# Input stage of sequence 0: next tile projected amid the inner sums; K = 128 in the product step; Wout loaded behind the x tiles

## What was changed

Four edits. (1) POOL loads Wout only behind the x tiles, on a semaphore of its own; `ld_small` counts to 64. (2) PE projects tile k+1 between the two halves of the inner sums of tile k-1, instead of tile k at the head of step k; `st` is now read from the SBUF copy `xy_s`, so the projection waits for `v_pj` alone. (3) `early` becomes 3 with the score weights still in step 1, and `y0` moves from step 6 to step 7; SP's store of `y0` moves one tile back. (4) The matmuls from `gte_s` take 128 rows in the product step (the rows without meaning are zero in `mg_s` and the identity), and L542 takes 65 rows like L540.

```diff
-    mg_s = sbt("mg_s", [97, ME], BF16)
+    mg_s = sbt("mg_s", [128, ME], BF16)
...
-    early = 2
+    early = 3
...
-            if t == 4:
+            if t == 5:
                 e.wait_ge(S["v_y0"], 3)
...
-        e.dma_start(out=wx_s[0:FM, 0:D], in_=wout_l).then_inc(S["ld_small"], 16)
-        e.dma_start(out=wx_s[FM:2 * FM, 0:D], in_=wout_l).then_inc(S["ld_small"], 16)
         for n in others[1::2]:
             e.sem_clear(S[n])
         e.sem_inc(go, 1)
         e.wait_ge(go, 2)
         for t in range(1, NT):
             xn_load(0, t, 0, 4)
+        e.dma_start(out=wx_s[0:FM, 0:D], in_=wout_l).then_inc(S["ld_wout"], 16)
+        e.dma_start(out=wx_s[FM:2 * FM, 0:D], in_=wout_l).then_inc(S["ld_wout"], 16)
...
-                mm = e.matmul(banks[b // 2][:, c0 + NA:c0 + NW], g[0:FM, :],
-                              eyeb_s[0:FM, 0:FM], start=True, stop=True)
+                mm = e.matmul(banks[b // 2][:, c0 + NA:c0 + NW], g,
+                              eyeb_s[0:65, 0:FM], start=True, stop=True)
...
         def phase_a():
+            def project_next(t):
+                e.wait_ge(S["s_xt"], 2 * (t + 1))
+                e.wait_ge(S["v_xt"], 2 * (t + 1))
+                e.wait_ge(S["v_pj"], 2 * t)
+                if t == 0:
+                    e.wait_ge(S["v_win"], 1)
+                    e.wait_ge(S["ld_small"], 64)
+                project_tile(t, pb[0:2], NX if t < early else NA)
+
             turn(0)
+            project_next(0)
             for k in range(NT + 3):
-                if k < NT:
-                    e.wait_ge(S["s_xt"], 2 * (k + 1))
-                    e.wait_ge(S["v_xt"], 2 * (k + 1))
-                    e.wait_ge(S["v_pj"], 2 * k)
-                    if k == 0:
-                        e.wait_ge(S["v_win"], 1)
-                        e.wait_ge(S["ld_small"], 96)
-                    if k > 0:
-                        e.wait_ge(S["v_st"], k)
-                    project_tile(k, pb[0:2], NX if k < early else NA)
                 if 0 <= k - 1 < NT:
                     ffn_in(k - 1)
...
                 if 0 <= k - 1 < NT:
-                    ffn_sum(k - 1, 0, FI)
-                if k == early - 1:
+                    ffn_sum(k - 1, 0, FI // 2)
+                if k + 1 < NT:
+                    project_next(k + 1)
+                if 0 <= k - 1 < NT:
+                    ffn_sum(k - 1, FI // 2, FI)
+                if k == 1:
                     score_weights()
-                if k == 6:
+                if k == 7:
                     e.wait_ge(S["ld_wtT"], 16)
                     e.wait_ge(S["v_pj"], 2 * (k + 1))
-                    e.wait_ge(S["v_st"], k + 1)
...
-            e.wait_ge(S["ld_small"], 96)
+            e.wait_ge(S["ld_wout"], 32)
...
                 if v == 1:
-                    e.matmul(ext, gte_s[0:97, blk(4 * k + b)], mg_s[:, D:ME], start=False,
+                    e.matmul(ext, gte_s[:, blk(4 * k + b)], mg_s[:, D:ME], start=False,
                              stop=True)
                     c0 = 2 * NX + (b % 2) * FM
-                    e.matmul(pb[4 + b // 2][:, c0:c0 + FM], gte_s[0:FM, blk(4 * k + b)],
-                             eyeb_s[0:FM, 0:FM], start=True, stop=True)
-                e.matmul(out[:], gte_s[0:97, blk(4 * k + b)], mg_s[:, half(v)],
+                    e.matmul(pb[4 + b // 2][:, c0:c0 + FM], gte_s[:, blk(4 * k + b)],
+                             eyeb_s[:, 0:FM], start=True, stop=True)
+                e.matmul(out[:], gte_s[:, blk(4 * k + b)], mg_s[:, half(v)],
                          start=False, stop=True).then_inc(S["p_mm"], 1)
...
-        e.memset(gte_s[64:96, :], 0.0)
-        e.memset(mg_s[64:96, :], 0.0)
+        e.memset(gte_s[64:128, :], 0.0)
+        e.memset(mg_s[64:128, :], 0.0)
...
                     e.wait_ge(S["p_tr"], st_free[p])
-                    e.tensor_tensor(out=st_view(p),
-                                    in0=of_block(psum[:, 0:2], NA, 0, FM).rearrange(
-                                        "p h b n -> p h b n"),
+                    e.wait_ge(S["v_pj"], 2 * k + 2)
+                    e.tensor_tensor(out=st_view(p), in0=four(xy_s[:, k % 4, :, 0:FM]),
```

More of the change, by code:

```diff
@@ L153, in build_in @@
     names = ["ld_eye", "ld_small", "v_pad", "ld_cols", "ld_set", "ld_win",
-             "ld_wqf", "ld_wtT",
+             "ld_wqf", "ld_wout", "ld_wtT",
              "p_late", "p_xt", "s_xt", "v_xt", "ld_wq", "ld_wk", "ld_wkT", "ld_wt", "ld_wqc", "d_wqc",
@@ L470, in score_weights @@
             e.wait_ge(S["v_const"], 1)
-            e.wait_ge(S["s_sT"], early - 1)
+            e.wait_ge(S["s_sT"], 1)
             for c in range(NCH):
@@ L498, in score_weights @@
                 for c in range(NCH):
-                    mm = e.matmul(pb[6][:, 384 + b * H:384 + (b + 1) * H],
+                    mm = e.matmul(pb[6][:, 256 + b * H:256 + (b + 1) * H],
                                   xT_s[:, b // 4, c, blk(b % 4)], wa_s[:, c, NX:NA],
@@ L951, in score_weights @@
             e.tensor_add(hc_s[:, 0:1], pb[6][0:H, 256:257], hb_s[:, 0:1])
-            e.wait_ge(S["p_dg"], FI * (early - 1))
+            e.wait_ge(S["p_dg"], FI)
             for v in range(2):
@@ L974, in score_weights @@
             e.tensor_copy(out=xs_s[:, 0:4 * early, 2:NS],
-                          in_=pb[6][:, 384:384 + 4 * early * H].rearrange(
+                          in_=pb[6][:, 256:256 + 4 * early * H].rearrange(
                               "p (b h) -> p b h", h=H)).then_inc(S["v_weff"], 1)
```

## What the kernel has to compute

```python
x = x + 0.5 * ffn(layernorm(x))
x = x + attn(layernorm(x))
x = x + 0.5 * ffn(layernorm(x))

# ffn: M = 64 channels, each with its own small network of 16 inner units
s = x @ Win + bin_                                   # (tokens, 64)
h = relu(s[..., None] * W1 + b1)                     # (tokens, 64, 16)
g = einsum('btmh,mh->btm', h, W2) + b2               # (tokens, 64)
out = g @ Wout + bout

# attn (additive attention, 16 heads)
q = x @ Wq + bq;  k = x @ Wk + bk
pooled_q = sum_s softmax_s((q @ Wqa + bqa) / 8) * q
qk = k * pooled_q
pooled_k = sum_s softmax_s((qk @ Wka + bka) / 8) * qk
out = (pooled_k * q) @ Wt + bt + q
```

## The kernel as it stood

| | us |
|---|---|
| median of 3 runs | 929.56 (929.23 to 930.34) |
| the profiled execution | 930.09 |
| its span on the slowest core (core 6) | 928.5 |
| spans of all cores | 922.8 to 928.5 |
| PE busy | 714.9 (77%) |
| DVE busy | 497.0 (54%) |
| ACT busy | 334.2 (36%) |

### One profiled run, no edit

The page is one execution under the profiler, slowest core; times in us unless marked ns, Lnnn a source line. Parts: engine busy times, 40 slices in busy tenths (PEclk is TensorE's granted clock), DMA queues, the critical chain, the costliest instruction groups (busy, mean ns, idle before and its releaser), DMA issues.

```text
span 928.5 us, 16434 instructions; the slowest of 8 cores (922.8 to 928.5 us)
## 1 busy us (share of the span) xinstructions
PE 714.9 (77%) x5240; PEld 394.2 (42%) x5298; DVE 497.0 (54%) x1373; ACT 334.2 (36%) x666; POOL 39.1 (4%) x62
## 2 busy tenths in 40 slices
PE   0258788756679999999999555457589999999984
PEld 0245556432334545545555233132334555555541
DVE  0463765633342356767877655423332456777776
ACT  0462764221202133446566454312111133333331
POOL 1110000000000000101011010000000000000000
PEclk9996776755579999999999676565689999999995
DMA  8899900894400453787887788918100001222225
GB/s 225 110 163 205 160 13 12 87 136 94 90 1 1 54 89 80 147 166 166 159 170 150 135 199 139 146 34 163 20 1 1 1 12 69 98 97 102 92 91 204
DMA packets 36388, 94.78 MB, mean 102 GB/s; under 512 B 5392, under 2 KB 9744, under 8 KB 34640
## 3 DMA queue, kind: packets, MB, share of 16 engines
q0 software_dynamic: 19072, 44.78, 34.5%
q1 hardware_dynamic: 17232, 48.94, 15.3%
HBM read 100.20 MB, written 38.01 MB: 149 GB/s over the span
## 4 chain that ended last, share of the span: by engine, by line
PE 68%; DVE 15%; issue 11%; ACT 3%; DVEq 1%; POOL 0%; POOLq 0%; another core or an unknown queue 0%; ACTq 0%
PE psum L789 22%; PE psum L525 6%; PE psum L757 5%; PE psum L532 5%; PE psum L802 4%; PE psum L792 3%; DVE hbuf_s L988 3%; PE psum L637 2%; PE psum L811 2%; PE psum L675 1%; PE psum L735 1%; PE psum L555 1%; PE psum L741 1%; PE psum L540 1%; DVE r_s L1354 1%
## 5 line engine op out<-in xcount | busy, mean ns | idle before, releaser
L789 PE MATMUL psum<-m_s,xT_s 128*128 128x512 bf16 x992 | 262.8, 378 | 2.8 <-DVE r_s L1354 2.1
L1416 ACT ACTIVATE junk_s<-xN_s 128x1024 bf16<-128x1024 bf16 x128 | 134.9, 1054 | 136.7 <-DVE xN_s L1273 123.7
L789 PEld LDWEIGHTS psum<-m_s,xT_s 128*128 128x128 bf16 x1024 | 98.3, 97 | 116.1 <-issue 2.4
L1273 DVE SCALAR_TENSOR_TENSOR xN_s<-psum,stat_r,xN_s 128x512 bf16<-128x512 f32 x128 | 95.1, 749 | 92.3 <-PE psum L802 90.4
L525 PE MATMUL psum<-hbuf_s,w2d_s 128*128 128x256 bf16 (+1 forms) x426 | 97.5, 328 | 42.4 <-DVE hbuf_s L988 39.4
L988 DVE TENSOR_SCALAR hbuf_s<-sT_s,inner_s,nb_s 128x256 bf16<-128x256 bf16 (+1 forms) x356 | 103.9, 358 | 25.4 <-ACT sT_s L1435 25.2
L792 PE MATMUL psum<-m_s,xT_s 128*128 128x130 bf16 x512 | 112.8, 220 | 1.0
L1354 DVE TENSOR_TENSOR r_s<-psum,xN_s 128x512 f32<-128x512 f32 x128 | 81.8, 683 | 15.8 <-PE psum L811 13.6
L525 PEld LDWEIGHTS psum<-hbuf_s,w2d_s 128*128 128x128 bf16 x432 | 42.9, 100 | 87.4 <-issue 73.6
L1442 ACT ACTIVATE hbuf_s<-sT_s,inner_s 128x256 bf16<-128x256 bf16 (+1 forms) x76 | 49.4, 650 | 51.2 <-PE psum L525 48.0
L792 PEld LDWEIGHTS psum<-m_s,xT_s 128*128 128x128 bf16 x512 | 49.3, 96 | 7.7
(11 more groups left out here) (227 smaller groups left out, 812.8 us busy)
## 6 DMA issues: line engine op xcount, KB each, us to landing
out<-r_s SPq DMA_DIRECT2D x64, 512.0 KB, 3.1
xN_s<-xN POOLq DMA_DIRECT2D x8, 1024.0 KB, 19.9
xT_s<-xT POOLq DMA_DIRECT2D x8, 1024.0 KB, 15.9
xN_s<-xN POOLq DMA_DIRECT2D x16, 512.0 KB, 8.9
r_s<-wqT_l SPq DMA_DIRECT2D x1, 4096.0 KB, 18.6
r_s<-wkT_l POOLq DMA_DIRECT2D x2, 2048.0 KB, 27.8
r_s<-wq_l POOLq DMA_DIRECT2D x2, 2048.0 KB, 22.3
m_s<-wk_l POOLq DMA_DIRECT2D x2, 2048.0 KB, 19.6
```

The lines of the kernel that those rows point to most:

```text
L789: e.matmul(out[:], xT_s[:, k, c, blk(b)], m_s[:, c, half(v)], start=(c == 0), stop=False)
L1273: e.scalar_tensor_tensor(out=xN_s[:, nb, half(v)], in0=banks[:, v, :], scalar=stats["r1"][:, nb:nb + 1], in1=xN_s[:, nb, half(v)], op0=ALU ...
L1416: e.activation(out=junk_s[:], in_=xN_s[:, nb, :], func=AF.Square, bias=0.0, scale=1.0, accum_out=stats[key][:, nb:nb + 1]).then_inc(S[name ...
```

## Measured

The kernel now needs 3.9% less time.

The changed kernel takes 892.97 us in the median of 4 runs (892.55 to 893.52), beside 929.50 of the kernel before (929.23 to 930.34): a ratio of 0.9606, interval 0.9589 to 0.9623. It is 36.5 us faster. The forecast was 886, with 880 to 893 as its own range; the result lies 0.03 us inside its upper end, and the gain is 7 us short of the 43.3 of the sum. The profiled execution took 892.92 us with a span of 891.4 on core 5, its slowest core. Where the same core is compared, this is core 5 in both kernels (926.9 before). In the changed code, the lines up to L555 keep their numbers (but `go` moves from L411 to L409), and those from L594 on stand 2 to 4 further down.

A forecast was written before the change was run, and what follows sets the result against it. PE bounds the product steps, a hand-over loop between engines the input stage, with DVE, ACT and PE idle before it. Savings 16.5 + 11.3 + 10 + 5.5 = 43.3 us off 928.5, plus 1.6, give 886.8, 886 for the median; range 880 to 893.

The forecast's parts named there:

- Part 1: Start of the input stage: Wout loaded behind the x tiles brings `go` and L900 earlier; 16.5 us, bounds 13 and 17.
- Part 3: Product step: 128 rows in all `gte_s` matmuls save 0.17 us a block over 64 blocks; 10 us taken, bounds 0 and 12.
- Part 4: Corrections with 65 rows throughout: 0.8 us saved per tile, eight tiles in the joined stage; 5.5 us taken, bounds 0 and 7.
- Part 2: Input stage: projection amid the sums, 8.2 for steps, 1.5 entry, 1.6 shorter last corrections; 11.3 us, bounds 2 and 16.
- the new loop's 11.6 us: Input stage, row to row on PE: a step takes 11.6 us instead of 13.66, bounds 10.5 and 12.6.
- the entry: Input stage up to `ffn_in(2)`: 2.2 us gained from L532 moving, less 0.7 for early score and projection work; +1.5, bounds -2 and +2.2.
- `y0` costs the same in either place: Input stage: `y0`, moved behind step 7's sums, costs its 6.64 us of matmuls and the copies in either place.
- the early `go` not coming: Rival at the start: the early `go` does not come or does nothing; 902.5 us, chance 7%.
- a delay not due to rows: Rival in product step and corrections: the delay around L800 is not from unequal rows; 901.5 us, chance 9%.
- lose the clock: Rival in the product steps: denser work makes the chip grant less clock; 954 us at 0.85, chance 2%.
- The transfers: Rival in the input stage: an `xy_s` store amid the loads holds DVE up to 12 us in step 4; 892 to 898, chance 10%.
- Wq hidden with 12 to spare: Stage B: the Wq load, started one step later against stage B, stays hidden with 12 us to spare of 23.6 slack.

The follow-up runs named there:

- best version: Kernel after with ACT issuing `sT` and the first copy first in an input step, plus five `xy_s` slots instead of four in sequence 0: 880.15 us, ratio 0.9469.
- ACT's new order: Kernel after with `sT` and the first copy first on ACT in an input step, feed-forward results, row and inverse later: 886.08 us, ratio 0.9538.

## Looking back

### Why the prediction was right or wrong

**Part 1, right.** 16.5 forecast, 16.0 by itself. L877 starts at 10.87 (11.5 worked out), L903 at 28.56 (28.2). The memset of 64 partitions took 3.47 us, as that of 32 did (34.22 on core 6 of before), so the 0 to 4.7 us set aside for it came out at nothing; DVE was ready 2.95 us early.

**Part 3, right in mechanism, small by 2.** 0.17 us per block were forecast, 0.20 came; alone it is worth 12.0, not 10. By stage (medians over the cores) it gave 6.5 in the joined stage and 5.9 in the last products, so the 2 us taken off for waits in the joined stage were not lost. It was a matter of unequal rows, and of the 64 in particular: 97 against 128 rows is nothing.

**Part 4, right in mechanism, too large.** 3.6 alone where 5.5 were taken for the joined stage and 1.6 for the last two steps of the input stage. Per tile the matmuls do come 0.8 to 0.9 us closer. By stage (medians over the cores, L542 alone against the kernel before) 4.6 came in the joined stage and 1.0 in the input stage, and the two stages B, which hold no correction, took back 1.9 together. That term was in no part of the sum. In the first 20 us of the second stage B the granted clock is 0.62 with the edit and 0.64 without on core 5, 0.59 and 0.65 on core 0; what it comes from is open. Parts 3 and 4 together: 16.0 against 17.1, one error of +2 and one of -3.5 that partly cancel.

**Part 2, wrong in size: 4.3 for 9.7** (11.3 with the corrections of the last two steps, counted above). The failing step is the new loop's 11.6 us. The same terms, from one row of PE to the next, as forecast, in the step of the kernel after that is shown above, and in the step of the best version (rows at 106.64 and 117.06):

| from row to row | forecast | after | best version |
|---|---|---|---|
| row until `sT` begins | 2.0 | 2.48 | 0.76 |
| `sT`, first copy, third group begins | 1.4 | 1.53 | 1.68 |
| last two groups of transposes | 1.2 | 1.43 | 1.47 |
| correction and eight units summed | 2.9 | 3.54 | 2.99 |
| projection | 2.8 | 3.31 | 2.08 |
| last eight sums | 1.3 | 0.97 | 1.44 |
| sum | 11.6 | 13.26 | 10.42 |

Three terms make up the miss of 1.66.

- The head of the loop, 0.5. I took ACT's time from the row to the inverse out of the earlier trace rows. In that trace ACT has done the feed-forward results before it (core 6 of before):

```profile
140.59 0.45 ACT L1450 ACTIVATE gte_s<-psum,small_s 64x256 bf16<-64x256 f32 x1
141.07 0.47 ACT L1452 ACTIVATE gte_s<-psum,small_s 64x256 bf16<-64x256 f32 x1
142.25 0.59 ACT L1471 ACTIVATE gte_s<-psum 1x512 bf16<-1x512 f32 x1 [0.71 <-PE psum L603]
```

  They lie in PE's wait of 1.43 us, the very wait that I struck out. With it went their cover, and they moved in front of the row.
- The projection, 0.5 here. I took 2.8, between the 2.25 and 3.40 of the earlier trace rows; the granted clock stayed at 0.74 over these steps, part at the full level of 2.4 GHz and part at 1.2, and projections took 2.7 to 4.1 over the cores and steps.
- Correction and the eight units, 0.6. I had 0.5 and 2.4; from the first L540 to the first unit it is 0.93 (DVE's second copy of the transposes stands ahead of the units), and half-clock sums trail the eighth unit by 0.5.

On core 5, by place: the start gives 15.5 to 16.5 forecast, the entry 1.3 (1.5), the steps from `ffn_in(2)` to `ffn_in(7)` with `y0` 2.9 (8.2), the last two steps 0.7 (1.6). Four steps at 12.84 in place of 11.6 are 5.0 of the 7.4 missing. Core 5 isn't typical in the middle two: in medians over the cores the entry gave 3.2, above its bound of 2.2, and the steps only 1.3, below theirs of 4.

A second term of part 2 was wrong, that `y0` costs the same in either place. From `ffn_in(2)` to `ffn_in(5)` the medians fall from 41.3 to 38.6 us, but from `ffn_in(5)` to `ffn_in(7)`, the stretch with `y0`, they rise from 27.9 to 29.5. The projection of the last tile, core 5, before (behind `y0`) and after (ahead of it):

```profile
164.59 2.24 PE L532 MATMUL psum<-wa_s,xT_s 128*128 128x146 bf16 x32
...
133.59 3.93 PE L532 MATMUL psum<-wa_s,xT_s 128*128 128x146 bf16 x32
```

Behind the 64 matmuls of `y0` it ran at a granted clock of 1.00 (164.5 to 166.7), ahead of them at 0.52 (133.5 to 137.4). No run moves `y0` alone, so how the 1.5 us divide is not shown.

**The rivals.** Of the early `go` not coming and of a delay not due to rows nothing came true. The products did not lose the clock: it is 1.00 in their windows after. The transfers do get in DVE's way, but by the store of the second tile, for 2.0 to 5.0 us on seven cores, not 12, and on the slowest core of the kernel after that is covered; in ACT's new order it costs 5.9. "Wq hidden with 12 to spare" held: landed by 179.35, first needed at 193.92.

The misses of parts 2 and 4 by themselves would have put the time above the range. That it stands at 892.97, just under 893, is owed to the 2 us that part 3 gave beyond its forecast, and is luck.

**What stays open.** That ACT's order was in the path is shown by the 6.9 us. Its gain has two pieces, though, the shorter waits and the higher granted clock (0.95 for 0.74), and no run separates them; by the table 1.2 of 2.8 us in a step are the projection's. What made the chip grant the higher clock the traces do not show.

### What to carry to other kernels

When an instruction leaves a loop of engines that hand over to each other, list for every in-order engine what lay beside the wait that goes: it does not vanish, it moves in front of the next thing, and it is there that the new bound is found. Before putting a price on a barrier, see what stands ahead of it in the queue that signals it; two loads that nobody needed yet cost 16 us because POOL stopped at them with `go` still behind. Do not put a small matmul of 64 rows among ones of 65, 97 or 128: filling it up with zero rows was free, a switch to 64 rows and back cost 0.2 us each time. And when one part of a forecast comes in high and another low, compare them stage by stage: here the total was inside the range while the loop it was about missed by more than half.

### What the runs showed of the hardware beyond what was expected

- A weight load of 64 rows between loads of 97 or 128 rows, and the one after it, start with their own matmuls instead of up to 0.06 us before them; 64 blocks with one such pair cost 12.0 us. 64 rows alternating with 65 cost 0.2 us a block as well. 97 against 128 rows cost nothing (-0.3 us, within the interval).
- POOL stood 20.3 us to issue one more load of x behind one x tile and four small loads, until that x tile had landed. The order of a queue decides what such a stop delays.
- A store of 128 KB took 17 us beside the big loads and 7.3 us one tile earlier; one extra slot (five for four) was worth 5.9 us in ACT's new order and nothing in the old one.
- The same 32 matmuls of a projection took 2.24 us in one kernel and 3.48 in another, with a granted clock of 0.95 and 0.74 in the stretches around them.
